# An attention and mixture-of-experts layer on one core: the high halves of the probabilities shared two and two between GpSimd and ScalarE

## What was changed

GpSimd rounds the high halves of query tiles 0 and 2 of each unit, where it rounded those of 0, 1 and 2. ScalarE rounds those of tiles 1 and 3, where it rounded that of tile 3. In the turns ScalarE's new rounding stands at the head of the turn, ahead of the first exponential. In the opening each rounding of ScalarE stands behind the exponential of the same tile number; that of tile 3 stood behind exponential 1 and stands behind exponential 3 now. VectorE's order is unchanged, and its `low` takes the counter that belongs to the engine of the tile.

```diff
-HI_POOL, HI_ACT = (0, 1, 2), [3]
+HI_POOL, HI_ACT = (0, 2), (1, 3)
...
             def turn(u, p, extra=None, ahead=True, behind=True):
 
+                if behind:
+                    high(u + 1, 1, 1 - p)
                 if ahead:
                     exponentials(u + 2, 0, p)
                 keep_context(u, p)
...
             for t in range(QT):
                 exponentials(1, t, 1)
-                if t == 1:
-                    high(0, QT - 1, 0)
+                if t in HI_ACT:
+                    high(0, t, 0)
```

## The program it belongs to

```python
def attention(x, latents, ...):              # B=2, 8 heads of 128
    xn, ln = layernorm(x, ...), layernorm(latents, ...)     # x: the context, latents: the 512 tokens
    q = ln @ Wq + bq
    k, v = split(concatenate([xn, ln], axis=1) @ Wkv + bkv)
    sim = einsum('bhid,bhjd->bhij', q * DH ** -0.5, k)      # 512 x 589 for each sequence and head
    attn = softmax(sim, axis=-1)
    return einsum('bhij,bhjd->bhid', attn, v) @ Wo + bo
x = x + tanh(g_xattn) * attention(ctx, layernorm(x), ...)
x = x + tanh(g_ffn) * experts(layernorm(x), ...)            # 8 routed branches, top 2, and a shared one
```

## The kernel as it stood

| | |
|---|---|
| time, median of 3 | 250.6 us |
| profiled execution | 251.57 us, span 249.8 us |
| busy, TensorE / VectorE | 229.8 us (92%) / 220.2 us (88%) |
| busy, ScalarE / GpSimd | 162.8 us (65%) / 98.8 us (40%) |
| chain that ended last | DVE 37%, PE 31%, issue 16%, ACT 6%, DMA 4%, POOL 2% |
| granted clock of TensorE | 0.993 |
| a turn of the loop, by VectorE's reciprocal (100.25 to 107.52) | 7.27 us |
| ScalarE idle before the first exponential of that turn | 1.72 us |

### One profiled run, no edit

One profiled execution on the slowest core, in us unless ns is written; L12 is line 12 of the kernel. 1 busy time (PEld: TensorE's weight loads), 2 busy tenths in 40 slices (PEclk: granted clock), 3 DMA queues, 4 the chain that ended last, 5 costly groups with the idle time before them and its releaser, 6 DMA issues.

```text
span 249.8 us, 6599 instructions
## 1 busy us (share of the span) xinstructions
PE 229.8 (92%) x2198; PEld 150.0 (60%) x2198; DVE 220.2 (88%) x503; ACT 162.8 (65%) x305; POOL 98.8 (40%) x125
## 2 busy tenths in 40 slices
PE   7859999879999999999989989879999999999992
PEld 2726344336767767777757667647766666656562
DVE  2897899999999999999999988983889998878785
ACT  2567889658677778777857666654675656665650
POOL 7460000133443334444319633089664931131311
PEclk9997999999999999999999999999999999999999
DMA  6980000058657665666865659545000000100001
GB/s 224 415 363 3 1 1 0 0 119 112 145 134 168 157 137 128 146 146 131 169 125 130 140 116 170 126 95 118 4 0 3 0 0 0 45 0 0 0 0 43
DMA packets 71546, 23.81 MB, mean 95 GB/s; under 512 B 67758, under 2 KB 71015, under 8 KB 71399
## 3 DMA queue, kind: packets, MB, share of 16 engines
q1 hardware_dynamic: 71328, 23.47, 39.2%
q10 hardware_dynamic: 199, 0.09, 0.1%
HBM read 6.26 MB, written 0.52 MB: 27 GB/s over the span
## 4 chain that ended last, share of the span: by engine, by line
DVE 37%; PE 31%; issue 16%; ACT 6%; DMA 4%; POOL 2%; DVEq 2%; ACTq 0%; POOLq 0%
DVE halves L690 12%; DVE w_att L675 6%; DVE x_tok L856 5%; ACT g_hi L545 4%; DVE v_lo L833 4%; PE ps_s L913 4%; PE ps_s L915 4%; PE ps_s L914 4%; PE ps_o L913 3%; DMA pt<-halves 3%; PE ps_o L915 3%; PE ps_o L914 3%; DVE z L596 2%; PE ps_t L913 2%; PE ps_t L914 2%
## 5 line engine op out<-in xcount | busy, mean ns | idle before, releaser
L310 POOL TENSOR_SCALAR halves<-w_att,scaled 128x640 f16<-128x640 f32 x48 | 45.0, 955 | 100.0 <-DVE scaled L684 95.6
L454 ACT ACTIVATE w_att<-w_att,shift 128x589 f32<-128x589 f32 (+1 forms) x64 | 49.8, 780 | 32.0 <-DVE w_att L675 31.9
L690 DVE SCALAR_TENSOR_TENSOR halves<-w_att,scaled,halves 128x640 f16<-128x640 f32 x64 | 58.1, 927 | 1.2 <-POOL halves L310 1.2
L675 DVE TENSOR_SCALAR_CACHE_REDUCE w_att<-ps_s 128x589 f32<-128x589 f32 (+1 forms) x64 | 48.6, 765 | 3.0 <-PE ps_s L915 2.9
L913 PE MATMUL ps_o<-pt,v_hi 128*128 128x128 f16 x256 | 47.7, 220 | 2.1 <-DMA pt<-halves 2.0
L914 PE MATMUL ps_o<-pt,v_hi 128*128 128x128 f16 x256 | 47.3, 219 | 0.0
L915 PE MATMUL ps_o<-pt,v_lo 128*128 128x128 f16 x256 | 47.3, 219 | 0.0
L913 PE MATMUL ps_s<-kv_hi,g_hi 128*128 (+2 forms) x128 | 37.0, 290 | 2.8 <-DVE w_att L675 2.8
L914 PE MATMUL ps_s<-kv_lo,g_hi 128*128 (+2 forms) x128 | 36.9, 289 | 0.0
L540 ACT ACTIVATE v_hi<-ps_s 128x512 f32<-128x512 f32 x36 | 21.5, 597 | 22.0 <-PE ps_s L915 21.8
L915 PE MATMUL ps_s<-kv_hi,g_lo 128*128 (+2 forms) x128 | 31.1, 289 | 0.0
(11 more groups left out here) (170 smaller groups left out, 495.4 us busy)
## 6 DMA issues: line engine op xcount, KB each, us to landing
w_s<-in_w_ffn SPq DMA_DIRECT2D x1, 3456.0 KB, 15.1
pt<-halves SPq DMA_TRANSPOSE x64, 2.8
x_tok<-in_x SPq DMA_DIRECT2D x2, 256.0 KB, 4.5
w_att<-in_wk_t SPq DMA_DIRECT2D x1, 512.0 KB, 4.6
w_att<-in_wq_t SPq DMA_DIRECT2D x1, 512.0 KB, 5.7
w_att<-in_wv_t SPq DMA_DIRECT2D x1, 512.0 KB, 6.8
pt<-in_L_xattn_Wo SPq DMA_DIRECT2D x1, 512.0 KB, 7.4
out<-x_tok SPq DMA_DIRECT2D x1, 256.0 KB, 2.5
```

The lines of the kernel that those rows point to most:

```text
L310: pool.tensor_scalar(halves[:, p, t, :, 0, :], probs[:, p, t, :, :], scaled[:, p * QT + t:p * QT + t + 1], 1.0, ALU.mult, ALU.mult).then_i ...
L454: act.activation(e, e, ACT.Exp, scale=-1.0, bias=shift[:, c], accum_out=denom[:, c]).then_inc(exp_done, 1)
L675: dve.tensor_scalar(w_att[:, bass.ds((p * QT + t) * PADDED, KEYS)], ps_s[bank][:, 0:KEYS], -EXP_SCALE, None, ALU.mult, ALU.min, accum_out= ...
L690: dve.scalar_tensor_tensor(halves[:, p, t, :, 1, :], probs[:, p, t, :, :], scaled[:, p * QT + t:p * QT + t + 1], halves[:, p, t, :, 0, :], ...
```

## Expected

The prediction took VectorE to bound the kernel from the end of the preparation to about 121 us. It added 3.4 us of opening stalls to 250.6 and took off 0.9 us for low halves: 253.1 us, range 251.8 to 254.2.

## Timing with the edit

Run time went up by 1.4%.

The changed kernel took 254.8 us, the median of 4 runs (253.85 to 256.1), against 250.61 us (250.48 to 250.81): 1.0137 times, 95% interval 1.0098 to 1.0176. Its profiled execution took 254.37 us, span 252.6 us.

A forecast was written before the change was run, and what follows sets the result against it.

The forecast's parts named there:

- two stalls of VectorE in the opening: Opening: low halves 1 and 3 wait for ScalarE's exponential and rounding; 1.7 us at tile 1, 3.4 us in all.
- VectorE bounds the kernel: From the end of preparation to about 121 us VectorE works without a gap, 7.27 us a turn; opening delay stays.
- ScalarE's extra rounding in the turns costs nothing: Turns: one more 0.81 us rounding fits ScalarE's 1.7 us idle time; first exponential at most 0.1 us later.
- 0.9 us back: Low halves beside GpSimd's dropped third rounding: 0.5 us from units' first low halves, 0.4 us from others on the path.
- The strongest rival: All 64 low halves lose GpSimd contention, up to 3.6 us: 250.4 us; chances 0.04 faster, 0.05 within 0.2%.
- the sum: Whole kernel: 250.6 + 3.4 - 0.9 = 253.1 us, from time before, opening stalls and low-half time back.

## Review

### Why the prediction was right in kind and short in size

The forecast was 253.1 us in a range of 251.8 to 254.2, slower at 0.91. The kernel took 254.8 us against 250.61 (1.0137 times, 1.0098 to 1.0176), so the direction was right and the median lies 0.6 us above the range. On a second chip the same kernel took 254.21 against 251.82 us, 2.4 us more, where the forecast was 2.5 us more.

- **Main cause: two stalls of VectorE in the opening, forecast at 3.4 us together, measured at 3.27 us.** The opening does maximum and low half of the four tiles in turn on VectorE. With ScalarE rounding tiles 1 and 3 behind its exponentials of the same number, each of these low halves waits for maximum, exponential and rounding in a row: VectorE was idle 1.67 us before each, and the opening took 10.61 us instead of 7.34. Put into the kernel before alone, this order again made the opening 10.61 us long and gave 254.24 us against 251.82. Taken out of the changed kernel alone, by putting each rounding one or two exponentials earlier, it made the opening 7.33 us long and gave 250.97 us. That pair shows it.
- **VectorE bounds the kernel, so what is lost in the opening stays lost: right.** The eight turns after the first took 58.25 us before and 58.24 us after, with VectorE's work back to back.
- **ScalarE's extra rounding in the turns costs nothing: right.** It stands in ScalarE's idle time. The first exponential of a turn came 0.15 us later after the reciprocal (1.31 against 1.16 us) where at most 0.1 was forecast, and the turn stayed at 7.27 us. The kernel with the new sharing and a free opening was 0.5% faster than before (0.995, 0.9921 to 0.9978).
- **0.9 us back because GpSimd's third rounding, which slowed low halves beside it, is gone: right in sum, not in its parts.** Net it was 0.85 us by medians with the opening's stalls taken out (251.82 to 250.97). The first turn lost its long low half (1.38 to 0.88 us): 8.05 us before, 7.70 us where the clock was full, and 7.95 us without the opening's stalls, as VectorE there waited 0.68 us for scores. One late turn, in which GpSimd had come late to its three roundings, went from 8.48 to 7.86 us. The first low half of the opening stayed at 1.41 us, since it overlaps the second rounding, which is still there; and in the eight turns it was still up to 1.05 us. The last four low halves went from 4.34 to 3.80 us, but then VectorE waited 0.58 us for ScalarE.
- **The strongest rival did not come true.** It was 250.4 us, if all 3.6 us by which the low halves exceed 0.87 us each were contention with GpSimd and came back. The mean low half went from 927 to 905 ns only, 1.4 us over 64 of them, and not all of that on the path.
- **What the sum left out: the clock.** The sum took TensorE's clock as given. In the first profile of the changed kernel TensorE was granted 0.50 from about 54.5 to 61.4 us, across the first turn, which took 9.60 us; with the clock at 1.00 through that turn it took 7.70 us, in a repeat of the same kernel and with 17 matmuls on zeros filling TensorE's idle opening. That is 1.9 us in an execution where the stretch falls badly. A term for it is missing in the sum, and it can be as large as the whole overshoot.
- **That the change brings the half clock about is not shown.** The opening's stalls lengthen one idle time of TensorE (its third wait there grew from 0.38 to 2.16 us in the first profile). But in the repeat the stretch began at 50.3 us, before the first stall, and the changed kernel without the stalls had one too, from 51.0 to 54.4 us. The one profile of the kernel before has none in the opening, yet one from 18.7 to 22.1 us. The eight runs of the kernel before on the second chip had mean clocks of 0.984 to 0.993, which overlap the changed kernel's 0.973 to 0.986.

What stays open is how much of the medians the clock explains, and with it why the first chip's median lies above the range. The 3.27 us of stalls less 0.97 us (0.35 in the first turn and 0.62 in the late one) is 2.3 us, close to the 2.4 us of the second chip. The 4.2 us of the first chip is 1.9 us more, as much as a badly placed stretch costs; but the one execution profiled there is 2.8 us over the kernel before, as it gained 1.95 us ahead of the opening by having no half clock there, and the slower ones were not profiled. With the filling matmuls the median was 255.44 us, not lower than 254.21 us, though its mean clocks were higher (0.991 to 1.000); its profile has half clock at 17.1 to 20.5 us and two waits of TensorE for DMA transfers (1.36 and 0.98 us). So something beside the clock moves these times as well.

### What to carry to other kernels

When work moves from an idle engine to one that works in program order, ask at every place where the order is written out, the opening too, what stands just ahead of it in the new engine's queue: an idle engine had the result long ready, the new one has it one dependent step late. Put the moved instruction close behind the last thing that it truly needs (here the scale), not beside the instruction of the same tile number. Here one exponential earlier for tile 1 and two for tile 3 were enough, and that alone turned 254.2 us into 251.0 us. And where runs of one program spread by more than the effect, compare the stages in the profiles, with the granted clock beside them, before giving the rest a cause.

### What the runs showed of the hardware that was not expected

- The same program meets half-clock stretches at different places: at 54.5 to 61.4 us in one execution, at 9.4 to 12.8 and 50.3 to 57.2 us in another. The Trainium skill, TensorE: Matmul & The Clock Gate, section on the clock gate, says that the activity window runs freely and does not restart with the kernel; the two traces agree in that the places differ, but do not show the window itself.
- What such a stretch costs depends on where it lies: 1.9 us across the first turn (9.60 against 7.70 us), nothing to the length of the opening when it lies inside (10.61, 10.61 and 10.60 us at mean clocks of 0.88, 0.68 and 1.00; and 7.33 us at 0.77 with the opening free, against 7.34 us at 1.00 before).
- It came although TensorE had not idled for more than 2.2 us at a time in the opening: after waits of 1.01, 1.44 and 2.16 us in one execution, and after 1.01 us and within the wait of 1.44 us in another.
- Low halves beside GpSimd's roundings took 0.88 to 1.42 us, and 0.85 to 0.88 us alone, while the maxima of the same engine stayed at 0.76 to 0.78 us. The Trainium skill, GPSIMD Engine Reference, section 1, says that VectorE instructions with two SBUF inputs contend with GpSimd for its interface; the low half has two such inputs, the maximum reads PSUM, and the trace agrees.
